# NF4 feed-forward: low-rank sums of unit 0 one step earlier, rectifiers of 15 units one step over

### What is the reference?

```python
NF4 = jnp.array([-1.0, -0.6961928, ..., 0.7229568, 1.0])          # 16 values
def dequant_nf4(codes, absmax, shape):
    vals = NF4[codes] * jnp.repeat(absmax, 64)
    return vals.reshape(shape)
w_up = dequant_nf4(w_up_codes, w_up_absmax, (2752, 1024)).T
y1 = x1 @ w_up + b_up + x1 @ w_up_lora_a @ w_up_lora_b             # rank 16
x2 = jax.nn.relu(y1)
w_down = dequant_nf4(w_down_codes, w_down_absmax, (1024, 2752)).T
y2 = x2 @ w_down + b_down + x2 @ w_down_lora_a @ w_down_lora_b
```

### What was edited?

`lora_z` and `low_z` are taken in step 1 where it was step 2. The rectifier's step was `max(3, u - 1, 1 + u + u // 5)`: units 0, 1 and 2 all in step 3, unit 3 in step 4, unit 5 in step 7. It becomes `u + u // 5 + 2` for units 0 to 15 and `u + u // 5 + 1` from unit 16: unit 0 in step 2, unit 1 in step 3 as before, units 2 to 15 one step later than before, the rest unchanged. In its step the rectifier now stands ahead of pass 3, not behind it.

```diff
@@ nf4_forward
+    LATE_HIDDEN = 16
...
         def hidden_step(u):
 
-            return max(3, u - AHEAD + LAGS[-1], 1 + u + u // 5)
+            return u + u // 5 + (2 if u < LATE_HIDDEN else 1)
...
@@ blk.scalar
-            run_steps([bends[0], (-2, 1, lora_z), bends[1], by_step(hidden_step, HJ, hidden), *bends[2:], ...
+            run_steps([bends[0], (-1, 1, lora_z), by_step(hidden_step, HJ, hidden), bends[1], *bends[2:], ...
...
@@ blk.vector
-            run_steps([limits[0], (-2, 1, low_z), *limits[1:], ...
+            run_steps([limits[0], (-1, 1, low_z), *limits[1:], ...
```

More of the change, by code:

```diff
@@ L1378, in _ @@
             bends = stages(unpack["bend"])
-            run_steps([bends[0], (-2, 1, lora_z), bends[1], by_step(hidden_step, HJ, hidden), *bends[2:], (-3, 1, lambda n, q, i: lora_high(1, q, i)),
+            run_steps([bends[0], (-1, 1, lora_z), by_step(hidden_step, HJ, hidden), bends[1], *bends[2:], (-3, 1, lambda n, q, i: lora_high(1, q, i)),
                        (-last_step - 2, 1, take_quarters), (-last_step - 3, 1, lora_z2)])
@@ L1425, in _ @@
             limits = stages(unpack["limit"])
-            run_steps([limits[0], (-2, 1, low_z), *limits[1:], (-3, 1, lambda n, q, i: lora_low(1, q, i)), by_step(out_step, KC, output)])
+            run_steps([limits[0], (-1, 1, low_z), *limits[1:], (-3, 1, lambda n, q, i: lora_low(1, q, i)), by_step(out_step, KC, output)])
         @blk.tensor
```

### What does the profiler show before the change?

How to read it: one execution, slowest core, us unless ns; L and a number is a source line. 1 busy time by engine, 2 the same in 40 slices (tenths; PEclk the granted TensorE clock), 3 DMA queues, 4 the chain that set the end, 5 groups by cost and what they waited for, 6 DMA issues and landing times.

```text
span 471.1 us, 4990 instructions; the slowest of 8 cores (467.2 to 471.1 us)
## 1 busy us (share of the span) xinstructions
PE 408.2 (87%) x1718; PEld 218.1 (46%) x1718; DVE 346.7 (74%) x495; ACT 294.3 (62%) x358; POOL 185.8 (39%) x125
## 2 busy tenths in 40 slices
PE   0202999898589999985999999999999999999996
PEld 0201556443244545452555555555545555555553
DVE  2699945488868798459399999897999999950000
ACT  0499226963643655248499899997998888830000
POOL 3210004469678275202145454455454554541000
PEclk9999999999979999997999999999999999999999
DMA  5999999796400103019974999777787788400000
GB/s 103 300 272 232 221 180 309 258 314 171 158 1 0 46 13 79 0 36 249 207 181 146 257 218 252 180 223 194 210 234 208 217 214 204 123 19 0 18 19 18
DMA packets 25882, 73.97 MB, mean 157 GB/s; under 512 B 4208, under 2 KB 7792, under 8 KB 25856
## 3 DMA queue, kind: packets, MB, share of 16 engines
q1 hardware_dynamic: 23248, 70.50, 54.6%
q0 software_dynamic: 2608, 3.15, 4.9%
HBM read 75.10 MB, written 1.68 MB: 163 GB/s over the span
## 4 chain that ended last, share of the span: by engine, by line
PE 48%; issue 4%; POOL 1%; DMA 1%; DVE 0%; SPq 0%; DVEq 0%; POOLq 0%
PE acc L1497 26%; PE acc L1451 20%; POOL w_attn L363 1%; DMA un_pool<-in_absmax 1%; PE acc L1473 1%; PE acc L1463 0%; PE acc L1480 0%; DVE nf_o L1414 0%; SPq L290 0%; DVEq L1256 0%; POOLq L352 0%
## 5 line engine op out<-in xcount | busy, mean ns | idle before, releaser
L328 ACT ACTIVATE nf_work<-nf_work,offs 128x1024 f32<-128x1024 f32 (+1 forms) x129 | 132.7, 1064 | 9.6 <-DVE nf_work L342 8.3
L342 DVE SCALAR_TENSOR_TENSOR nf_work<-nf_codes,nf_work 128x1024 f32<-128x1024 int32 (+1 forms) x114 | 126.8, 1167 | 5.9 <-ACT nf_work L328 5.8
L1451 PE MATMUL acc<-w_gu,w_attn 128*128 128x410 f32 x240 | 88.4, 525 | 1.0 <-ACT nf_x L1375 0.8
L1451 PEld LDWEIGHTS acc<-w_gu,w_attn 128*128 128x128 f32 x240 | 45.7, 194 | 39.4 <-issue 36.7
L1497 PE MATMUL acc<-nf_x,un_pool 128*128 128x410 f32 x176 | 61.5, 508 | 0.0
L1497 PE MATMUL acc<-nf_x,w_attn 128*128 128x410 f32 x176 | 61.0, 507 | 0.0
L363 POOL TENSOR_TENSOR w_attn<-w_attn,un_pool 128x1024 f32<-128x1024 f32 x16 | 37.7, 2359 | 54.3 <-DVE w_attn L342 54.3
L1193 PE MATMUL ly_pO<-w_attn,ly_xnt 128*128 128x512 f32 x128 | 56.9, 596 | 1.5 <-ACT ly_xnt L988 1.5
L1497 PEld LDWEIGHTS acc<-nf_x,un_pool 128*128 128x128 f32 x176 | 33.2, 189 | 28.0 <-issue 28.0
L1497 PEld LDWEIGHTS acc<-nf_x,w_attn 128*128 128x128 f32 x176 | 33.4, 190 | 27.3 <-issue 27.3
L1051 POOL TENSOR_TENSOR ly_mv<-ly_mv,ly_mhalf 128x1 f32<-128x1 f32 x16 | 11.7, 730 | 80.2 <-DVE ly_mv L830 80.2
(11 more groups left out here) (205 smaller groups left out, 588.0 us busy)
## 6 DMA issues: line engine op xcount, KB each, us to landing
nf_codes<-in_codes SPq DMA_DIRECT2D x30, 512.0 KB, 5.0
un_pool<-in_absmax SPq DMA_DIRECT2D x48, 256.0 KB, 5.7
w_attn<-in_am SPq DMA_DIRECT2D x16, 512.0 KB, 13.9
w_attn<-in_aw SPq DMA_DIRECT2D x16, 512.0 KB, 11.8
nf_absmax<-in_absmax SPq DMA_DIRECT2D x28, 256.0 KB, 5.8
w_attn<-in_codes SPq DMA_DIRECT2D x6, 512.0 KB, 7.1
nf_codes<-in_codes SPq DMA_DIRECT2D x8, 384.0 KB, 4.9
un_pool<-in_absmax SPq DMA_DIRECT2D x10, 192.0 KB, 4.9
```

The source lines that it names most:

```text
L328: nc.scalar.activation(work[:, 0:n], (codes if i == 0 else work)[:, 0:n], ACT.Prelu, scale=scale, bias=offs[:, i:i + 1], alpha=leak).then_ ...
L342: nc.vector.scalar_tensor_tensor(out=(slots[u % len(slots)] if last else work)[:, 0:n], in0=codes[:, 0:n], scalar=offset, in1=work[:, 0:n] ...
L1451: last = mm(y, w[:, k * P:(k + 1) * P], xt[:, k], start=(k == 0 and (not odd or u == 1)), stop=(k == KC - 1 and odd))
```

### How long did it take before?

| | us |
|---|---|
| median of three runs | 496.35 |
| lowest and highest of them | 470.17, 521.94 |
| profiled execution, span of the slowest core | 471.1 |
| spans of the eight cores | 467.2 to 471.1 |
| TensorE busy in it | 408.2 (87%) |
| VectorE busy | 346.7 (74%) |
| ScalarE busy | 294.3 (62%) |
| GpSimd busy | 185.8 (39%) |

### Did it help?

The edit saved 1.3% of the run time.

| | before | after |
|---|---|---|
| timings, us | 470.17, 521.94, 496.35, 469.9 | 464.72, 464.59, 465.18, 465.74 |
| median, us | 483.26 | 464.95 |
| profiled span, slowest core, us | 471.1 | 462.8 |
| TensorE busy, us | 408.2 | 405.1 |
| VectorE, ScalarE busy, us | 346.7, 294.3 | 343.2, 294.1 |

The ratio, without the two high timings of before, is 0.9871, 95% interval 0.9843 to 0.9899: some 6 us, 1.3%, faster. Executions in which some cores were granted 0.81 of full clock for some 150 us of the NF4 part are left out of ratios, and such cores out of core spans; the two high timings themselves, 496.35 and 521.94, have no trace and are taken to be of this kind.

The account below looks back on a forecast made before the run. TensorE, almost never idle from unit 2 of the NF4 part on, was taken as the bound. Terms 3.6 + 0.5 + 2.5 - 1, said to be 6.5 us, from the 496.35 median gave 489.9 us, range 461 to 496.

Parts of the forecast that it names:

- The wait for z: Before units 0 and 1's low-rank product: z about 3.6 us earlier, 0.6 us of the 4.21 us gap stays.
- The slow clock behind the gap: Matmuls after the gap, at 0.60 clock: 3.3 us slow on one core, nearer 2 expected on the others.
- Unit 0's rectifier: Taken a step earlier, it removes TensorE's 0.79 us wait as well; 0.5 us in the sum.
- ScalarE's 7.4 us wait for unit 2's sum: This wait goes, so unpacking of unit 5 and later moves forward about 8 us and keeps ahead of TensorE.
- What is given back: Unit 5's rectifier a step later makes TensorE wait about 1 us at the low-rank product that needs it.
- The sum: Total saving: 3.6 + 0.5 + 2.5 - 1, given as 5.6 to 7, say 6.5 us.
- the base of the total: The saving was subtracted from the median of 496.35 us, giving 489.9 us.

### Why the prediction named the right cause and the wrong total

The change makes the kernel 1.3% faster (0.9871, 0.9843 to 0.9899) because TensorE, on which everything from the NF4 part's second unit on depends, stands 0.7 us idle before the first low-rank product where it stood 4.2, and no longer runs at a lowered clock behind the gap. It took two moves: z one step earlier, and unit 0's rectifier too, since with only z early TensorE waited 5.4 us for that rectifier instead.

- **The wait for z.** Forecast: z 3.6 us earlier, 0.6 us of the wait left. Measured: 4.21 or 4.22 us before on all cores, 0.70 after. z had only been queued behind three passes on ScalarE and three on VectorE.
- **The slow clock behind the gap.** Forecast: 3.3 us on one core, nearer 2 on the others, all won, and 0.6 us too short to lower the clock. Measured: on the core that the forecast was read from, the granted clock was 0.60 behind the gap; in the changed kernel it is 1.00 on every core. Apart from waits, the products from the first low-rank product (units 0 and 1) to the next (units 2 and 3) took 1.5 to 3.0 us less (median 2.3). The 3.3 of that one core measured 3.0: the forecast counted 4 matmuls at full clock as 1.41 us, and a row of 4 takes 1.65. That the clock has a price of its own was shown with the rectifiers moved and z left late. From the first matmul of unit 1 to the low-rank product of units 2 and 3 that kernel took 17.9 us, with the clock at 0.62 behind the gap; with the same gap filled by some 3.5 us of spare matmuls it took 16.3 us, with the clock at 1.00, and z was no earlier. So 1.6 us of that stretch is the clock's, not z's lateness. The Trainium skill, TensorE: Matmul & The Clock Gate, Part 1, says that an idle TensorE falls back to half its clock until it has been active again; the trace agrees (0.50, the 1.2 GHz level, behind a wait of 5.4 us in the kernel with only z early).
- **Unit 0's rectifier.** Forecast: a wait of 0.79 us goes as well, 0.5 in the sum. It went (0.2 to 1.1 us, median 0.5), and as a term of the sum that holds. What the forecast did not see is that z's 3.6 us hang on it. With z early and the rectifiers left alone, TensorE waited 5.41 us for that rectifier, the clock fell behind it, and the kernel was 1 to 2 us slower than before. The wait in the profile of before was what remained of this lateness behind the wait for z and the slow matmuls after it. Moving the rectifiers alone gave 0.9959, z alone nothing, both 0.9871. z and unit 0's rectifier earlier, with the other rectifiers in their old steps, gave 0.9854 (0.9819 to 0.9889), so this one rectifier is the one that z needs. (0.9959 and 0.9854 are from a second chip, against the kernel before on it.)
- **ScalarE's 7.4 us wait for unit 2's sum.** Forecast: it goes, and the unpacking of unit 5 moves 8 us forward. It did (GpSimd's pass of unit 5 from 239.10 to 228.70, of which 2.3 is an earlier start of the part), but that was not the gain: with it gone and z late the kernel was 0.4% faster. The Trainium skill, TensorE: Matmul & The Clock Gate, Architectural detail, says that ScalarE's queue is strictly first in, first out; the trace agrees, since unpacking that was ready stood 7.42 us behind one rectifier. It matters only as far as TensorE runs out of weights, and that was 0.26 us.
- **What is given back.** Forecast: about 1 us at the low-rank product of units 6 and 7, for unit 5's later rectifier. Measured: 1.22 us on all eight cores; with that one rectifier put back the wait was gone and the stretch from unit 1's first matmul to that product 1.29 us shorter.
- **The sum.** Forecast: 6.5 us, though its own terms, 3.6 + 0.5 + 2.5 - 1, add up to 5.6. The stretch from unit 1's first matmul to the low-rank product of units 6 and 7, which holds every wait that changed, is 5.0 us shorter in the median. The ratio says 6.1 (4.7 to 7.4); in the two profiled executions unit 1 also began 1.8 us earlier in the median of the cores, in work that no edit touches.
- **The step that failed: the base of the total.** The forecast of 489.9 us took the saving from the median of 496.35. The measured time is 464.95. The terms had been read from an execution with a span of 471.1 us, near the lowest timing of 470.17. From 470.17 the same saving gives 463.7. The two higher timings have no trace, so what made them high is inferred: of seven later executions of the same kernel two took 469.8 and 472.6 us, and five took 497 to 499, in each of which two or four cores had spans of 493 to 497 us and a mean granted clock of 0.92 or 0.93. None of the seven reached 522. Timings 26 and 52 us apart should have been a reason to ask which of them the trace belongs to, not to widen the range downward from their middle.

### What carries over to other kernels?

When an engine waits twice in series, the second wait as the profile shows it is only what the first leaves of it: ask when its releaser would come if the first were gone, and move both. In a queue that runs in order, put what the critical engine waits for ahead of work that is merely early, and what will wait for that engine as late as its own reader allows: unit 0's rectifier, left where it was, cost a wait of 5.4 us once z came early, and unit 5's one step later cost 1.3. Price an idle time of TensorE with the slow matmuls behind it; here a 4.2 us gap cost another 1.5 to 3.0. And before a saving is taken from a time, make sure that the time is that of the execution from which the saving was read.

### What did the runs show of the hardware that I had not expected?

Waits of 0.70 and 1.22 us left the granted clock at 1.00; waits of 4.2 and 5.4 us were followed by 0.50 on every core. The fall can come within the wait or only after work has resumed: on core 6 of the kernel before the clock still read 1.00 in the idle stretch from 213.5 to 217.8 us, and 0.60 behind it.

```profile
213.50:217.80 4.30, 0.09 (x2) 0.01 (x1) 4.20 (x6) 4.25 (x5) 0.00 (x0) 1.00 1.01 254
```

How much time it cost differed from core to core with the same gap (1.5 to 3.0 us), which spread the stretch from unit 1's first matmul to the low-rank product of units 6 and 7 over 1.8 us before (41.9 to 43.7) and not at all after (37.2).
